# Attention chain: the norm of the tile four steps ahead, made behind the addition of an output

**Profiler page.** One profiled execution on the slowest core, in us unless ns is written; L12 is line 12 of the kernel. 1 busy time (PEld: TensorE's weight loads), 2 busy tenths in 40 slices (PEclk: granted clock), 3 DMA queues, 4 the chain that ended last, 5 costly groups with the idle time before them and its releaser, 6 DMA issues.

```text
span 1167.9 us, 31400 instructions
## 1 busy us (share of the span) xinstructions
PE 1021.4 (87%) x12940; PEld 807.0 (69%) x12941; DVE 632.4 (54%) x1292; ACT 468.5 (40%) x1354; POOL 234.5 (20%) x522
## 2 busy tenths in 40 slices
PE   7999999988888789999699999998999958645993
PEld 5777777667766566666477777777778746545993
DVE  3777777745676622222277777774334254662441
ACT  2655555555655401111165556562223324340110
POOL 2211211231122120000132111110000020063553
PEclk9999999998888869999799999999999978766997
DMA  7111111099102110102521111104300035002221
GB/s 206 40 45 38 47 38 38 23 274 379 49 2 75 56 50 29 34 27 67 191 64 43 38 46 38 40 27 150 141 2 2 2 102 189 4 34 76 48 47 24
DMA packets 56467, 82.50 MB, mean 71 GB/s; under 512 B 9476, under 2 KB 38047, under 8 KB 56048
## 3 DMA queue, kind: packets, MB, share of 16 engines
q1 hardware_dynamic: 49760, 69.07, 19.2%
q0 software_dynamic: 6576, 11.54, 4.0%
HBM read 69.06 MB, written 13.44 MB: 71 GB/s over the span
## 4 chain that ended last, share of the span: by engine, by line
PE 71%; DVE 7%; issue 7%; DMA 6%; POOL 4%; ACT 4%; POOLq 0%; DVEq 0%; SPq 0%; ACTq 0%
PE bank L439 10%; PE bank L451 10%; PE bank L475 5%; PE bank L1898 5%; PE bank L1608 5%; PE bank L1626 4%; DMA out<-work,L1m_token 4%; PE bank L465 3%; PE bank L527 3%; PE bank L1903 2%; POOL out L2610 2%; PE bank L1956 2%; PE bank L1035 1%; PE bank L407 1%; PE bank L504 1%
## 5 line engine op out<-in xcount | busy, mean ns | idle before, releaser
L606 ACT ACTIVATE big<-bank,softmax_max 128x257 f32<-128x257 f32 x256 | 120.2, 482 | 111.1 <-DVE softmax_max L689 111.1
L439 PE MATMUL bank<-big,xw 128*128 128x256 f32 x512 | 141.4, 400 | 0.8 <-DMA big<-in_ctxT 0.8
L451 PE MATMUL bank<-xw,big 128*128 128x256 f32 x512 | 124.8, 387 | 0.0
L695 DVE COPY big<-bank 128x512 f32<-128x512 f32 x128 | 88.5, 691 | 50.9 <-PE bank L475 50.9
L439 PEld LDWEIGHTS bank<-big,xw 128*128 128x128 f32 x512 | 90.2, 195 | 32.2 <-issue 23.2
L451 PEld LDWEIGHTS bank<-xw,big 128*128 128x128 f32 x512 | 93.1, 192 | 14.5 <-issue 2.8
L336 POOL TENSOR_TENSOR big<-big,last_masks 128x8 f32<-128x8 f32 x64 | 15.8, 247 | 330.9 <-DVE big L721 330.9
L475 PE MATMUL bank<-consts,big 128*128 128x128 f32 x512 | 80.4, 280 | 1.9 <-DVE big L695 1.2
L721 DVE TENSOR_TENSOR big<-big,softmax_inverse 128x1028 f32<-128x1028 f32 x64 | 78.6, 1229 | 2.2
L689 DVE TENSOR_REDUCE softmax_max<-bank 128x4 f32<-128x1028 f32 x64 | 78.0, 1219 | 2.5 <-PE bank L465 1.7
L475 PEld LDWEIGHTS bank<-consts,big 128*128 128x128 f32 x512 | 58.5, 140 | 28.8 <-DVE big L695 20.8
(11 more groups left out here) (333 smaller groups left out, 1956.6 us busy)
## 6 DMA issues: line engine op xcount, KB each, us to landing
big<-in_ctxT SPq DMA_DIRECT2D x64, 257.0 KB, 2.7
big<-in_L_ffn_w SPq DMA_DIRECT2D x16, 1024.0 KB, 18.7
big<-in_L_ffn_w1T SPq DMA_DIRECT2D x8, 1024.0 KB, 13.6
big<-in_L_ffn_w2T SPq DMA_DIRECT2D x8, 1024.0 KB, 12.2
work<-row_slots SPq DMA_DIRECT2D x16, 162.5 KB, 2.4
row_slots<-zeros POOLq DMA_DIRECT2D x2, 1280.0 KB, 18.6
big<-in_L_attn_Wkv SPq DMA_DIRECT2D x1, 2048.0 KB, 11.5
scratch_in<-zeros POOLq DMA_DIRECT2D x2, 960.0 KB, 8.9
```

The source lines that it names most:

```text
L439: t = eng.matmul(bank_k[:, m], wk[:, k, m * P:(m + 1) * P], ctxT[b % 2][:, k, 0:2 * P], start=k == 0, stop=k == DK - 1)
L451: t = eng.matmul(bank_v[:, c], ctxT[b % 2][:, k, c * P:(c + 1) * P], wv[:, k], start=k == 0, stop=k == DK - 1)
L606: t = eng.activation(probs[b % 2][:, r], bank_s[:, r], ACT.Exp, bias=neg_max[:, b % 2, r:r + 1], accum_out=row_sum[:, b % 2, r:r + 1])
L695: eng.tensor_copy(probsT[:, c], bank_pT).then_inc(pT_ready, 1)
```

**Timings so far.**

| | before |
|---|---|
| median of 3 runs | 1169.44 us (1167.64 to 1176.84) |
| profiled execution, its own time | 1169.61 us |
| its span in the trace | 1167.9 us |
| granted TensorE clock, mean | 0.926 |
| PE busy | 1021.4 us (87%) |
| DVE busy | 632.4 us (54%) |
| ACT busy | 468.5 us (40%) |
| POOL busy | 234.5 us (20%) |

**Reference program.**

```python
x = x + _L0_xattn_ref(_layernorm(x), ctx_1024, ctx_1024, ...)
x = x + _L0_attn_ref(_layernorm(x), ...)     # local + latent attention, gated, 16 heads of 16
x = x + _L0_ffn_ref(_layernorm(x), ...)      # x + msa(ln1(x)), then a top-1 mixture of experts
x = x + _L1_xattn_ref(...); x = x + _L1_attn_ref(...); x = x + _L1_ffn_ref(...)

# in _L0_ffn_ref
x = x + _msa(_layernorm(x, ln1_w, ln1_b), w_qkv, w_proj)     # softmax(q k^T / 4) v per head
x = x + _moe_mlp(_layernorm(x, ln2_w, ln2_b), gate_w, gate_b, w1, w2)
```

**Change tried.**

`normalise(t + 4)` is called at another place of DVE's list for the step: behind `add_output(t - 3)`, where it stood behind `transposed(t)`. `statistics(t + 5)` stays last.

```diff
                     if on(t - 3):
                         add_output(t - 3)
+                    if on(t + 4):
+                        normalise(t + 4)
                     if on_third(t - 11):
                         third_statistics(t - 11)
                     if on_third(t - 12):
@@
                     if on(t):
                         sums(t)
                         transposed(t)
-                    if on(t + 4):
-                        normalise(t + 4)
                     if on(t + 5) and t + 5 >= TILES:
                         statistics(t + 5)
```

**Estimate beforehand.** No engine is full in the chain (about 255 to 403 us); TensorE idles behind the norm. Gains of 5.6 us less 0.5, about 5 us of 1169.4, gave 1164.4 us, 8 times in 10 between 1158.5 and 1169.

**Outcome.** Run time stayed within half a per cent, down by 0.37%.

| | before | after |
|---|---|---|
| median, 20 runs each | 1171.74 us (1165.84 to 1178.21) | 1167.70 us (1161.95 to 1173.67) |
| ratio | | 0.9963, 95% interval 0.9947 to 0.998 |
| profiled execution, its own time | 1169.61 us | 1168.62 us |
| its span in the trace | 1167.9 us | 1166.9 us |
| granted TensorE clock, mean | 0.926 | 0.928 |

The changed kernel is about 4.3 us faster (0.37% of 1171.7), clear of the noise and far from 1%. The two profiled executions differ by only 1.0 us, so the cause has to be read from the stage where the list was changed, and the size from the repeated runs.

A forecast was written before the change was run, and what follows sets the result against it.

The forecast's parts named there:

- the steps at 329 and 350 us: Odd chain steps where TensorE waits 2.59 and 2.22 us before its transposes; the early norm was to gain 1.9 and 2.0 us.
- the step at 310 us: Chain step with a 1.38 us wait; given only 0.3 us, as the next gate product also waits for a ScalarE copy.
- two more: The two chain steps left, where TensorE waits for the norm before its transposes; 0.7 us gain given to each.
- The charge against it: DVE's delay in the chain: early norm stalls some tenths on POOL's reciprocal deviation, little idle time at 325.51; 0.5 us in all.
- The rival of 1176 us: In eight two-operation norm steps, POOL stall and 0.92 us precede row sums: 7 us, no TensorE gain; no separate chance given.

**Why the prediction was right in its direction and size, and where it missed.**

**The cause: TensorE waited for the norm, and no longer does.** The prediction said that TensorE stood idle for 7.2 us because the norm of a pair lay behind the softmax in DVE's list, and that the early place frees it. After the change that wait is gone. With the norm early in the odd steps alone, where the transposes follow, the kernel took 1167.26 us, a ratio of 0.9974 to the kernel before; early in the even steps alone 1169.86 us, 0.9993, and the wait stayed at 7.8 us. Three extra DVE operations ahead of the late norm doubled the wait to 14.4 us and made the kernel 5.0 us slower; the same operations ahead of the early norm cost nothing that can be measured (ratio 0.9962, as against 0.9963 without them). So DVE's time between the softmax and the transposes is on the path, and the same time ahead of the early norm is hidden.

**The size: forecast 1164.4 us from 1169.4, a gain of 5.0 us; measured 4.3 us (0.37%), from 1171.74 to 1167.70 us.** The time lay in the range of 1158.5 to 1169. Of the 3.3 us between the forecast and the measured time, 2.3 us are the starting point, three runs of the kernel before against twenty. That the gain came out so near was in part luck: the steps were given more than they gained directly, and the clock, which the sum left out, gave something back.

**The step that failed: the gain of single steps.** The prediction gave 1.9 and 2.0 us to the steps at 329 and 350 us, 0.3 us to the step at 310 us, the only one that it held to be limited by ScalarE, and 0.7 us each to two more. From the first product behind the gates of such a step to the output product of the next, the profiled runs took 9.94 us before and 9.95 us after at 310, 9.28 and 8.01 us at 329, 7.75 and 7.42 us at 350. That is a gain of 0.0, 1.3 and 0.3 us. Of the two more, only one had a wait for the norm (0.98 us at 284 us); the transposes at 366 us had none, and four waits in all were one less than the prediction summed. What the forecast overlooked is that the output product of the next step waits for ScalarE's copy of the transposed pair. Before the change it already did so in two of the three: the copy at 311.49 us took 1.02 us and the product began at 312.61 us, and the copy at 350.48 us ended at 351.50 us and the product began at 351.60 us, though this copy had itself waited 0.36 us for the transposes. With the norm early, TensorE reached that product sooner and stood there instead, 7.5 us in four waits. With this copy put ahead of ScalarE's value copies in the changed kernel, the wait fell to 0.3 us and the kernel took 1160.62 us, a ratio of 0.9915: the wait had moved rather than gone, and it had a price. The Trainium skill, in "TensorE: Matmul & The Clock Gate" under "Architectural detail: the array is 16× 32×32, not 1× 128×128", says that ScalarE's queue is strictly first in, first out; the trace agrees, as the copy began only where the value copies ended, 1.9 us and more after the pair had been transposed.

**The term that was left out: the granted clock.** The sum counted idle microseconds only. In the profiled runs, from the first product behind the gates at 303 us (301 us after the change) to the router's logits, TensorE's time without a product stayed at 16.7 and 16.6 us, while its 1830 products were busy for 83.6 us before and 80.4 us after, at a mean granted clock of 0.91 and 0.95. In the kernel before, TensorE stood still for 2.59 us ahead of the transposes at 329 us, and then ran at the lower level, 1.2 GHz: the output product at 332 us took 2.07 us, and 1.13 us where the clock was at 2.4 GHz. From this output product to the next, and from the one at 352 us to the next, the time went from 9.26 to 8.76 us and from 6.26 to 5.29 us, at a clock of 0.81 instead of 0.76 and 1.00 instead of 0.84: 0.5 and 1.0 us that the sum did not have. The Trainium skill, in "TensorE: Matmul & The Clock Gate" under "Part 1: The HAM clock gate", has the clock set to one of two levels by how busy the array has lately been; these rows show both levels. With five extra products in these waits and the norm left late, the chain from step 4 to the logits ran at a clock of 0.96 and took 109.1 us instead of 115.0. These are single profiled runs.

**What stays open is the clock's share of the 4.3 us.** In the profiled run with the norm early in the odd steps alone, the stretch that took 100.3 us before and 97.0 us after took 98.6 us, with 15.4 us without a product and a clock of 0.92, so there most of the gain was idle time. Over the repeated runs the mean clock went from 0.926 (35 runs) to 0.930 (20 runs), and with DVE's extra work ahead of the late norm to 0.924. But in the kernel with the extra products the mean clock was 0.932 and the time did not move (1170.53 us, ratio 1.0001), and its profiled run lost 8.7 us behind the chain, with a gap of 3.0 us that was not there before. There a higher mean clock brought no gain.

**The charge against it was right to be small.** The early norm does wait for POOL's reciprocal deviation, 4.3 us in four waits of up to 1.2 us, where the prediction spoke of some tenths each. What these waits cost cannot be told apart; but 5.9 us more of DVE busy time in that place cost nothing that can be measured. The rival of 1176 us, in which the softmax sets each step, failed for the same reason.

**What to carry to other kernels.**

When an early operation takes a wait away, follow the waiting engine to its next semaphore before crediting the whole wait: here 7.2 us of waiting for DVE became 7.5 us of waiting for a ScalarE copy, and moving that copy ahead of the eight value copies, with the norm already early, brought some 5.6 us beyond the 4.3 us of the first move. To price a place in an engine's list, put known extra work there: some 6 us of DVE time cost 5.0 us behind the softmax and nothing measurable ahead of it. Before crediting a difference between two profiled runs to a change, look for the point where they part: here half of the 6.7 us by which the chain was shorter in the profiled run lay ahead of the first wait that the change removed. Where TensorE's waits are a few microseconds apart, read its busy time for the same products beside its idle time, since the clock moves between them.

**What the runs showed of the hardware.**

Some of TensorE's waits of 1.7 to 2.6 us were followed by a stretch at half clock. In the kernel before, 332 to 336 us is wholly at 0.50, behind a wait of 2.59 us:

```profile
328.00:332.00 4.00, 2.80 (x72) 2.36 (x72) 1.66 (x5) 3.25 (x10) 1.80 (x6) 0.71 0.00 0
332.00:336.00 4.00, 4.00 (x25) 3.58 (x16) 2.14 (x4) 0.09 (x1) 0.35 (x2) 0.50 0.00 0
```

Others were not: in the kernel before the clock stayed at 1.00 behind a wait of 1.38 us at 310 us, and in the changed kernel it stayed at 1.00 behind a wait of 2.26 us:

```profile
347.73:353.02 5.29, 5.29 (x144) 4.24 (x144) 2.49 (x7) 2.04 (x6) 1.17 (x4) 1.00 0.43 131
```

So the length of the last wait alone does not tell whether the clock falls.

A wait that the profile puts down to "issue" can be a wait for another engine: four of them ended 0.10 us after the same ScalarE copy, and went when that copy was moved. It can also be a pause without any semaphore: that of 1.82 us inside the weighing of step 4 stood between the 70th and the 71st of 80 products, and its cause stays open.
